# Gathering a row for every step in layer 4 of a graph network, and adding the gathered rows four steps at a time

## Chip, cores and metric

The kernel runs on one core of a Trainium2 chip. The metric is the device time of one execution in microseconds (us); lower is better. A program of this kind is one launch of about 142,000 instructions on five engines (TensorE = PE, VectorE = DVE, ScalarE = ACT, GpSimd = POOL, SyncE = SP), which share the on-chip memory SBUF; TensorE writes its products to PSUM.

## Reference: what is computed

Four graph layers run over 6,250 nodes of 128 features and 106,250 edges that are sorted by their target node. Each normalizes the nodes, computes something per edge from gathered source rows, sums it per target node and adds it to the nodes. The change touches only the fourth, an attention layer with 4 heads of 32 features:

```python
sent = einsum('ef,fhd->ehd', nodes[senders], Ws_k) + Ws_b
e_att = sent + einsum('ef,fhd->ehd', edges, We_k) + We_b
recv = einsum('ef,fhd->ehd', nodes[receivers], Wr_k) + Wr_b
logits = einsum('ehd,do->eho', mish(e_att + recv), attn_w) + attn_b
w = exp(logits - seg_max[receivers])
w = w / segment_sum(w, receivers)[receivers]
out_nodes = segment_sum(w * e_att, receivers)
```

## The kernel before

**Tiles, blocks, steps.** The edges lie in 831 tiles of 128; the nodes in 49 blocks of 128. A step is one (tile, block) pair in which some edge of the tile goes to a node of the block. There are 880 steps, more than tiles, because a tile at the border of two blocks takes part in two steps. Two rows of numbers, made at the start of the program, say for each step which tile (`self.til`, on chip `step_tile`) and which block (`self.blk`, `step_block`) it takes. An engine that needs such a number reads eight at once into registers with one TENSOR_LOAD, at line L780 of `steps` (GIVEN = 8).

**The step loop.** `steps` writes each engine's program as a pipeline: at step r, part p of the engine's list works on step r minus its lag. A number of turns is written out, the rest is a hardware loop of 32 steps (`unit=N`) in this layer. On VectorE the written-out turns are `max(behind + 1, begin)`; `begin` was 3 here.

**Layer 4 (`att_edges`).** First `node_products` makes the table `t_sent` (nodes times Ws) in device memory. Then for each step:

- GpSimd gathers the 128 source rows of a *tile* (not of a step) from `t_sent` into `rows`, a ring of 32 slots (`gather_tiles`, L687). The slot is the tile's number modulo 32. It waits until the tile 32 before is used (for that it reads `steps_of_tile`), and until the gather 8 before has landed; then it raises `order` by one, which tells the others that one more tile is there.
- SyncE loads the edge features and a broadcast row of relative targets.
- VectorE makes the selection matrix `selT` for four steps at once (`select_turned`, L722).
- TensorE forms edge features times We plus `selT` times the receiver rows in PSUM (L1747, L1749), four steps to a bank (`ae_pz`).
- VectorE adds the gathered rows to that: `add_up` at lag 5, one L1800 of 128 columns per step, into the ring `z`. It gets the step's tile number t from `self.til`, waits until `order` has reached t + 1, and reads slot t modulo 32.
- For four steps at once VectorE multiplies with the attention vector (L1807) and ScalarE makes the inverse of mish (five activations, L1717 to L1721); VectorE finishes mish (L1817) and the logit (L1828). For eight steps at once come the mask (L1836), the running maximum (L1841, L814, L817, on TensorE L822, back to VectorE L827) and the exponentials (L1729, L1731).
- VectorE selects (L729) and scales (L1860); TensorE sums per node (L1767); VectorE adds each step's sum to its block (`add_scaled` at lag 32: L836, and L838 at every eighth step).

The index list `idx` that GpSimd gathers with has 128 columns and is refilled by VectorE 16 at a time (L663, from the integers `src_i`, after a wait on `order`).

Of the kernel before, what the change touches and what calls it, by code (L numbers as in the profile page):

```python
# [21 lines left out]
I32 = mybir.dt.int32  # L22
ALU = mybir.AluOpType
# [7 lines left out]
P = 128  # L31
D = 128
U = 16
G = 4
B = U // G
PAD = 64
IDX = 128
BEHIND = 8
TOP = 1023
GIVEN = 8  # L40
# [44 lines left out]
def hold(eng, sem, value, go=None):  # L85

    if isinstance(value, int):
        if value > 0:  # L90
            eng.wait_ge(sem, value)
        return
    eng.wait_ge(sem, value)
    if go is not None:
        eng.wait_ge(go, 1)
# [42 lines left out]
class Program:  # L138
# [527 lines left out]
    def gather_tiles(self, pool, table, rows, R, idx, idx_made, used, gathered, order):  # L666
# [29 lines left out]
        for n in range(max(T - BEHIND, 0), T):  # L696
            pool.wait_ge(gathered[n % U], (n // U + 1) * 16)
            pool.sem_inc(order, 1)

    def four(self, row):  # L700
# [949 lines left out]
    def att_edges(self):  # L1650
# [3 lines left out]
        H, S, F = s.heads3, s.steps, D // s.heads3  # L1654
        Q, R, N = 8, 32, 32
        q = {k: self.sem(f"ae_{k}") for k in ("idx", "selT", "projected", "target", "z", "inverse", "weighed", "mish",
                                              "reduced", "logit", "consts", "exped", "cc", "vals", "sel", "summed",
                                              "added", "ready", "order", "chain")}
        top = self.top_sems("ae")
        gathered = [self.sem(f"ae_gathered{r}") for r in range(U)]  # L1660
        loaded = [self.sem(f"ae_loaded{r}") for r in range(U)]
        landed = [self.sem(f"ae_landed{h}") for h in range(G)]
        with ExitStack() as c:
            at = Arena(self.big, self.hn, self.srcf[:], self.typ[:])
            rows = at.take([P, R, D])
# [5 lines left out]
            zw = at.take([P, G, B * D])  # L1671
            idx = at.take([P, IDX], I32)
            we = at.take([P, D])
# [12 lines left out]
            @block.gpsimd  # L1686
            def _(pool):
                self.gather_tiles(pool, self.t_sent, rows, R, idx, q["idx"], q["z"], gathered, q["order"])

# [82 lines left out]
            def _(dve):  # L1772
                v = nc.vector
                v.tensor_copy(idx[:], self.src[:, 0:IDX]).then_inc(q["idx"], IDX // U)
                dve.wait_ge(q["consts"], 48)
# [13 lines left out]
                def front(at):  # L1789
                    if at.k % U == 0:  # L1790
                        self.refill(dve, at, idx, self.src, q["idx"], q["order"])
                    self.select_turned(dve, at, relrow, landed, selT, q["target"], q["selT"])

                def add_up(at, t):
                    if at.k % B == 0:
                        hold(dve, q["target"], at.n + B)
                        hold(dve, q["summed"], at.n + B - N)
                    h, k = at.k // B % G, at.k % B
                    dve.wait_ge(q["order"], (t & TOP) + 1)
                    v.tensor_tensor(z[:, at.k, 0:D], rows[:, bass.ds(t % R, 1), :].rearrange("p o d -> p (o d)"),  # L1800
                                    psZ[h][:, k * D:(k + 1) * D], ALU.add).then_inc(q["z"], 1)

# [60 lines left out]
                def add(at, b):  # L1863
                    if at.k % 2 == 0:
                        hold(dve, q["summed"], at.n + 2)
                    if at.k % Q == 0:
                        hold(dve, q["cc"], self.batch(at, Q) + 1)
                    j = at.k % 2 * (D + H)
                    self.add_scaled(dve, at, b, Q, self.acc, psO[at.k // 2 % 2][:, j:j + D + H], cc, q["added"])
                self.steps(dve, [(0, front), (5, add_up, self.til), (6, weigh), (13, mish), (14, reduce), (15, logit),  # L1870
                                 (18, row), (19, low), (24, select), (25, scale), (32, add, self.blk)], unit=N,
                           begin=(IDX - 2 * U) // N)

# [127 lines left out]
```

## Time and profile before

| | |
|---|---|
| median of 3 runs | 7790.72 us (7788.81 to 7792.4) |
| the profiled execution | 7792.08 us, of which its span 7790.3 us |
| busy over the whole span | PE 66%, PEld 60%, DVE 55%, ACT 20%, POOL 60% |
| layer 4's step loop | about 6090 to 7751 us of the span |
| busy there (6300 to 6600) | PE 62%, DVE 77%, ACT 48%, POOL 50%; DMA engines 39% |
| granted TensorE clock there | 0.78 of full speed |

The profile is one execution of the program. Its times in the timeline are counted from the start of the span. The start of an instruction minus the start of the one before it on the same engine is what that one cost the engine; the duration of a VectorE instruction is about 0.08 us longer than this, because neighbours overlap. Engine names with a q (DVEq) are the engine's sequencer: register work, waits, branches and register loads, which no busy share counts.

### The profile page before, as it was taken

The numbers are of one execution on the slowest core, as the hardware profiler recorded it, in microseconds if no ns is written. First come the engines' busy times: TensorE is split into PE (matmuls) and PEld (weight loads), VectorE is DVE, ScalarE is ACT, GpSimd is POOL, SyncE is SP. The second block draws the span as 40 slices with busy tenths as digits, with TensorE's granted clock in tenths as the row PEclk, the third lists the DMA queues.
The fourth block names the chain that finished last, engine by engine and source line by source line (L and its number), as shares of the span: only waits on it lengthen the run. The fifth ranks groups of instructions, "written<-read, shape, count | busy, mean of one in ns | idle before, by whom it ended". The sixth has DMA issues, their size and how long they took to land. (4 is left out here: it accounts for less than half of the span.)

```text
span 7790.3 us, 142418 instructions
## 1 busy us (share of the span) xinstructions
PE 5180.1 (66%) x23150; PEld 4695.9 (60%) x23151; DVE 4284.1 (55%) x13580; ACT 1568.6 (20%) x3946; POOL 4708.7 (60%) x4221
## 2 busy tenths in 40 slices
PE   3999999747777655555554187777776666666664
PEld 2988888747777644444444143677775555555554
DVE  6555555565555511111111356666666777777777
ACT  3000000000000022222222054000000544444443
POOL 1766666257777688888888300677776555555452
PEclk9999999955555566656566598555555877777777
DMA  2333333135544366666666702434442433333332
GB/s 69 99 91 87 86 86 86 45 108 137 134 133 133 103 121 108 108 108 108 108 110 107 165 7 99 116 101 103 103 103 75 128 105 102 103 103 103 101 104 66
DMA packets 695311, 791.37 MB, mean 102 GB/s; under 512 B 105040, under 2 KB 463824, under 8 KB 695008
## 3 DMA queue, kind: packets, MB, share of 16 engines
q1 hardware_dynamic: 407344, 472.81, 21.1%
q0 software_dynamic: 233568, 284.24, 20.5%
q10 hardware_dynamic: 54096, 31.69, 1.5%
q14 instruction: 284, 2.33, 0.1%
q8 instruction: 19, 0.31, 0.0%
HBM read 661.46 MB, written 126.85 MB: 101 GB/s over the span
## 5 line engine op out<-in xcount | busy, mean ns | idle before, releaser
L1312 POOL DMA_INDIRECT t_out<-two_sums,aux x880 | 1368.1, 1555 | 301.2 <-issue 177.2
L687 POOL DMA_INDIRECT two_sums<-t_sent,two_sums x831 | 843.6, 1015 | 834.2 <-DVE two_sums L1800 553.9
L687 POOL DMA_INDIRECT aux<-t_rel,aux x831 | 840.9, 1012 | 788.7 <-DVE aux L1174 535.8
L687 POOL DMA_INDIRECT two_sums<-t_gat,two_sums x831 | 825.8, 994 | 582.8 <-DVE h_norm L966 246.5
L1354 PE MATMUL so_pe<-h_norm,aux 128*128 x1760 | 569.4, 426 | 813.0 <-DVE aux L722 813.0
L687 POOL DMA_INDIRECT aux<-t_h,aux x831 | 821.1, 988 | 432.6 <-DVE aux L1174 176.9
L1354 PEld LDWEIGHTS so_pe<-h_norm,aux 128*128 128x128 f32 x1760 | 468.3, 322 | 870.2 <-issue 870.2
L1149 PE MATMUL in_sum_p<-aux 128*128 x1760 | 687.1, 494 | 356.5 <-POOLq L686 303.9
L1149 PE MATMUL rel_sum_p<-aux 128*128 x1760 | 686.8, 494 | 144.0 <-POOLq L686 77.7
L1386 DVE COPY aux<-scatter_rows 128x4 int32 (+1 forms) x220 | 39.9, 182 | 1296.1 <-DMA t_out<-two_sums,aux 1296.1
L903 PE MATMUL ge_po<-h_norm 128*128 128x136 f32 x1760 | 703.9, 505 | 57.7 <-DVE h_norm L966 54.9
L1149 PEld LDWEIGHTS in_sum_p<-aux 128*128 128x128 f32 x1760 | 464.5, 324 | 385.5 <-issue 383.2
L1149 PEld LDWEIGHTS rel_sum_p<-aux 128*128 128x128 f32 x1760 | 465.2, 325 | 167.9 <-issue 162.9
L1363 PE MATMUL so_pc<-two_sums 128*128 128x136 f32 x1760 | 560.9, 421 | 1.5 <-ACT two_sums L1344 1.3
L1164 PEld LDWEIGHTS rel_sum_p<-inverse_counts,two_sums 128*128 128x128 f32 x1760 | 470.7, 328 | 149.4 <-issue 149.0
L1749 PE MATMUL ae_pz<-aux,two_sums 128*128 x1760 | 450.0, 347 | 128.3 <-DVE two_sums L722 127.7
L1767 PE MATMUL ae_po<-two_sums,h_norm 128*128 128x132 f32 x1760 | 475.7, 365 | 77.4 <-DVE acc L836 71.9
L903 PEld LDWEIGHTS ge_po<-h_norm 128*128 128x128 f32 x1760 | 469.9, 328 | 86.6 <-issue 40.0
L887 PE MATMUL ge_pe<-two_sums,ident 128*128 x1760 | 505.8, 361 | 0.7 <-POOLq L686 0.7
L885 PEld LDWEIGHTS ge_pe<-target_scores,two_sums 128*128 128x128 f32 x1760 | 492.2, 335 | 18.5 <-issue 18.2
L1225 DVE TENSOR_TENSOR acc<-acc,in_sum_p 128x135 f32 x880 | 256.0, 291 | 435.4 <-PE in_sum_p L1155 425.8
L1344 ACT ACTIVATE two_sums<-so_pc 128x136 f32<-128x136 f32 x880 | 248.0, 282 | 1163.0 <-PE so_pc L1363 1101.8
(287 smaller groups left out, 11247.6 us busy)
## 6 DMA issues: line engine op xcount, KB each, us to landing
two_sums<-t_relrow SPq DMA_DIRECT2D x660, 256.0 KB
two_sums<-t_srcrow SPq DMA_DIRECT2D x220, 256.0 KB
aux<-t_relrow SPq DMA_DIRECT2D x220, 256.0 KB
aux<-t_srcrow SPq DMA_DIRECT2D x220, 256.0 KB
h_norm<-in_edge_t SPq DMA_DIRECT2D x880, 64.0 KB, 2.4
two_sums<-t_out SPq DMA_DIRECT2D x16, 1700.0 KB, 8.2
t_rel<-aux SPq DMA_DIRECT2D x50, 448.0 KB, 2.5
t_out<-two_sums ACTq DMA_DIRECT2D x8, 1768.0 KB
```

What stands on the lines that cost most here:

```text
L687: nc.gpsimd.indirect_dma_start(rows[:, r % R, :], None, table, bass.IndirectOffsetOnAxis(idx[:, r:r + 1], 0))\
L885: nc.tensor.matmul(e, self.matrix(selT, at.k), self.strg[:, bass.ds(b, 1), :], start=True, stop=False)
L887: nc.tensor.matmul(e, self.ident[:], rows[:, bass.ds(t % R, 1), D:D + H], start=False, stop=True)\
L903: nc.tensor.matmul(psO[at.k % 4][:, 0:D + H], self.matrix(sel, at.k), vals[:, at.k, :], start=True, stop=True).then_inc(q["summed"], 1)
L1149: m = nc.tensor.matmul(o[:, 0:D], self.matrix(sel, at.k), rows[:, bass.ds(t % R, 1), :].rearrange("p o d -> p (o d)"), start=True, stop=True)
L1164: nc.tensor.matmul(psW[k // B][:, (k % B) * 8:(k % B + 1) * 8], self.matrix(selT, k), self.inv[:, bass.ds(b, 1), :], start=True, stop=True ...
L1225: v.tensor_tensor(a, a, psO[at.k % len(psO)][:, 0:width], ALU.add).then_inc(q["added"], 1)
L1312: nc.gpsimd.indirect_dma_start(self.t_out[r % TABLES], bass.IndirectOffsetOnAxis(idx[:, r:r + 1], 0), sums[:, r, :], None, compute_op=ALU. ...
L1354: nc.tensor.matmul(psE[k // B][:, (k % B) * D:(k % B + 1) * D], self.matrix(selT, k), self.hn[:, bass.ds(b, 1), :], start=True, stop=True) ...
L1363: nc.tensor.matmul(psC[at.k % 4][:, 0:136], self.matrix(same, at.k), vals[:, at.k, :], start=True, stop=True).then_inc(q["joined"], 1)
L1749: nc.tensor.matmul(e, self.matrix(selT, at.k), self.aux[:, bass.ds(b, 1), :], start=False, stop=True)\
L1767: nc.tensor.matmul(psO[at.k // 2 % 2][:, j:j + D + H], self.matrix(sel, at.k), z[:, at.k, :], start=True, stop=True).then_inc(q["summed"], 1)
```

## The change

GpSimd now gathers 128 rows for every *step* (880 gathers instead of 831), with the source numbers in step order (`src_f`, which was there already), into slot r modulo 16 of a ring of 16. A step's slot is thus known when the program is written, and neither the tile number nor the counter `order` is needed by VectorE. Four gathers share one semaphore (`gathered[0..3]`), and GpSimd waits only for the slot to be free. `add_up` runs once for four steps, at lag 3 of the last of them, over 512 columns (L1821 in the new file). The index list has 64 columns; its refill casts from float and waits for nothing. VectorE writes out two turns instead of three. In the new file L722, L729, L836, L838, L1807, L1817, L1828, L1860 are L743, L750, L857, L859, L1828, L1838, L1849, L1881.

```diff
--- before.py
+++ after.py
@@ -36,6 +36,7 @@
 PAD = 64
 IDX = 128
 BEHIND = 8
+STEPS_IDX = 64
 TOP = 1023
 GIVEN = 8
 TABLES = 8
@@ -697,6 +698,26 @@
             pool.wait_ge(gathered[n % U], (n // U + 1) * 16)
             pool.sem_inc(order, 1)
 
+    def refill_steps(self, dve, at, idx, idx_made):
+
+        if at.k % U == 0 and not (isinstance(at.n, int) and not STEPS_IDX <= at.n + 2 * U < self.s.steps):
+            self.nc.vector.tensor_copy(idx[:, bass.ds((at.n + 2 * U) % STEPS_IDX, U)],
+                                       self.srcf[:, bass.ds(at.n + 2 * U, U)]).then_inc(idx_made, 1)
+
+    def gather_steps(self, pool, table, rows, idx, idx_made, used, gathered, issued):
+
+        R, N = rows.shape[1], len(gathered)
+
+        def gather(at):
+            if at.k % U == 0:
+                hold(pool, idx_made, at.uses(U) + 1)
+            hold(pool, used, at.n + 1 - R)
+            pool.sem_inc(issued, 1)
+            self.nc.gpsimd.indirect_dma_start(rows[:, at.k % R, :], None, table,
+                                              bass.IndirectOffsetOnAxis(idx[:, at.k:at.k + 1], 0))\
+                .then_inc(gathered[at.k // B % N], 16)
+        self.steps(pool, [(0, gather)], unit=STEPS_IDX)
+
     def four(self, row):
 
         return row.rearrange("p (o n) -> p o n", o=1).broadcast_to([P, B, row.shape[1]])
@@ -1652,16 +1673,16 @@
 
         nc, s, io, go = self.nc, self.s, self.io, self.setup_done
         H, S, F = s.heads3, s.steps, D // s.heads3
-        Q, R, N = 8, 32, 32
+        Q, R, N = 8, 16, 32
         q = {k: self.sem(f"ae_{k}") for k in ("idx", "selT", "projected", "target", "z", "inverse", "weighed", "mish",
                                               "reduced", "logit", "consts", "exped", "cc", "vals", "sel", "summed",
-                                              "added", "ready", "order", "chain")}
+                                              "added", "ready", "issued", "chain")}
         top = self.top_sems("ae")
-        gathered = [self.sem(f"ae_gathered{r}") for r in range(U)]
+        gathered = [self.sem(f"ae_gathered{r}") for r in range(G)]
         loaded = [self.sem(f"ae_loaded{r}") for r in range(U)]
         landed = [self.sem(f"ae_landed{h}") for h in range(G)]
         with ExitStack() as c:
-            at = Arena(self.big, self.hn, self.srcf[:], self.typ[:])
+            at = Arena(self.big, self.hn, self.typ[:])
             rows = at.take([P, R, D])
             z = at.take([P, N, D + H])
             relrow = at.take([P, G, B * P])
@@ -1669,7 +1690,7 @@
             sel = at.take([P, G, B * P])
             ea = at.take([P, U, D])
             zw = at.take([P, G, B * D])
-            idx = at.take([P, IDX], I32)
+            idx = at.take([P, STEPS_IDX], I32)
             we = at.take([P, D])
             lg = at.take([P, 2, Q, H])
             off = at.take([P, S])
@@ -1685,7 +1706,7 @@
 
             @block.gpsimd
             def _(pool):
-                self.gather_tiles(pool, self.t_sent, rows, R, idx, q["idx"], q["z"], gathered, q["order"])
+                self.gather_steps(pool, self.t_sent, rows, idx, q["idx"], q["z"], gathered, q["issued"])
 
             @block.sync
             def _(sp):
@@ -1771,7 +1792,7 @@
             @block.vector
             def _(dve):
                 v = nc.vector
-                v.tensor_copy(idx[:], self.src[:, 0:IDX]).then_inc(q["idx"], IDX // U)
+                v.tensor_copy(idx[:], self.srcf[:, 0:STEPS_IDX]).then_inc(q["idx"], STEPS_IDX // U)
                 dve.wait_ge(q["consts"], 48)
                 v.tensor_copy(attn4[:].rearrange("p (b f) -> p b f", f=F),
                               attn[:].rearrange("p (o f) -> p o f", o=1).broadcast_to([P, B * H, F]))\
@@ -1787,18 +1808,18 @@
                 dve.wait_ge(top["low"], 2)
 
                 def front(at):
-                    if at.k % U == 0:
-                        self.refill(dve, at, idx, self.src, q["idx"], q["order"])
+                    self.refill_steps(dve, at, idx, q["idx"])
                     self.select_turned(dve, at, relrow, landed, selT, q["target"], q["selT"])
 
-                def add_up(at, t):
-                    if at.k % B == 0:
-                        hold(dve, q["target"], at.n + B)
-                        hold(dve, q["summed"], at.n + B - N)
-                    h, k = at.k // B % G, at.k % B
-                    dve.wait_ge(q["order"], (t & TOP) + 1)
-                    v.tensor_tensor(z[:, at.k, 0:D], rows[:, bass.ds(t % R, 1), :].rearrange("p o d -> p (o d)"),
-                                    psZ[h][:, k * D:(k + 1) * D], ALU.add).then_inc(q["z"], 1)
+                def add_up(at):
+                    if at.k % B < B - 1:
+                        return
+                    h, k = at.k // B % G, at.k - B + 1
+                    hold(dve, gathered[h], at.uses(U) * 64 + 64)
+                    hold(dve, q["target"], at.n + 1)
+                    hold(dve, q["summed"], at.n + 1 - N)
+                    v.tensor_tensor(z[:, k:k + B, 0:D], rows[:, k % R:k % R + B, :],
+                                    psZ[h][:].rearrange("p (s d) -> p s d", d=D), ALU.add).then_inc(q["z"], B)
 
                 def weigh(at):
                     if at.k % B == B - 1:
@@ -1867,9 +1888,9 @@
                         hold(dve, q["cc"], self.batch(at, Q) + 1)
                     j = at.k % 2 * (D + H)
                     self.add_scaled(dve, at, b, Q, self.acc, psO[at.k // 2 % 2][:, j:j + D + H], cc, q["added"])
-                self.steps(dve, [(0, front), (5, add_up, self.til), (6, weigh), (13, mish), (14, reduce), (15, logit),
+                self.steps(dve, [(0, front), (3, add_up), (6, weigh), (13, mish), (14, reduce), (15, logit),
                                  (18, row), (19, low), (24, select), (25, scale), (32, add, self.blk)], unit=N,
-                           begin=(IDX - 2 * U) // N)
+                           begin=1)
 
     def output(self):
 
```

**VectorE, first step of the loop's turn.** Before (names in `waits` are those of the semaphores' first users; `kept_61` is the reused `order` counter; an ISA row is a wait or register instruction of the sequencer):

```order
L722 TENSOR_SCALAR two_sums<-two_sums,partition_index 128x512 [waits load_x_29]
L780 ISA
L780 TENSOR_LOAD step_tile
L1799 REGISTER_ALU x2
L1800 ISA [waits kept_61]
L1800 TENSOR_TENSOR two_sums<-two_sums,ae_pz 128x128
L93 ISA
L1817 SCALAR_TENSOR_TENSOR h_norm<-ae_u,h_norm 128x512 [waits p_fetched_32,p_ask_31]
```

The same place in the changed program:

```order
L743 TENSOR_SCALAR two_sums<-two_sums,partition_index 128x512 [waits load_x_29]
L94 ISA
L1838 SCALAR_TENSOR_TENSOR h_norm<-ae_u,h_norm 128x512 [waits p_fetched_32,p_ask_31]
L94 ISA
L750 ISA [waits p_taken_41]
L750 TENSOR_TENSOR two_sums<-iota_row,rel_dst 128x512
L94 ISA
L1881 TENSOR_TENSOR two_sums<-two_sums 128x4x128 [waits p_marked_37]
L801 REGISTER_ALU
L801 TENSOR_LOAD step_block
```

The load of eight tile numbers and a single add have gone from between the selection and mish; the load of the block numbers stays where it was, behind the scale.

**VectorE, third step of a group of eight.** Before, between the running maximum and the next selection:

```order
L836 TENSOR_TENSOR acc<-acc,ae_po 128x132
L1799 REGISTER_ALU x2
L1800 ISA [waits kept_61]
L1800 TENSOR_TENSOR two_sums<-two_sums,ae_pz 128x128
L827 REGISTER_ALU [waits ge_gathered4_96]
L827 TENSOR_SCALAR minus_max<-ae_pm 128x1
L93 REGISTER_ALU
L836 ISA [waits p_stored_42,p_taken_41]
L836 TENSOR_TENSOR acc<-acc,ae_po 128x132
L1799 REGISTER_ALU x2
L1800 ISA [waits kept_61]
L1800 TENSOR_TENSOR two_sums<-two_sums,ae_pz 128x128
```

And now:

```order
L857 TENSOR_TENSOR acc<-acc,ae_po 128x132
L94 ISA
L94 REGISTER_ALU [waits ge_gathered9_101]
L1821 TENSOR_TENSOR two_sums<-two_sums,ae_pz 128x4x128 [waits p_taken_41,load_x_29]
L848 REGISTER_ALU [waits ge_gathered4_96]
L848 TENSOR_SCALAR minus_max<-ae_pm 128x1
L94 REGISTER_ALU
L857 ISA [waits p_stored_42,p_taken_41]
L857 TENSOR_TENSOR acc<-acc,ae_po 128x132
L94 REGISTER_ALU
L857 ISA [waits p_stored_42]
L857 TENSOR_TENSOR acc<-acc,ae_po 128x132
```

One wide add stands where a single one stood, and two block adds (the second waits for the first) now follow each other with nothing between them. The same happens at the seventh step of the eight.

**GpSimd, inside the gather loop.** Before, each gather waits for two things (a used slot, and the landing of the gather 8 before):

```order
L682 REGISTER_ALU
L687 DMA two_sums<-t_sent,two_sums 128x128 [waits p_blank_30,ge_gathered7_99]
L682 REGISTER_ALU
L687 DMA two_sums<-t_sent,two_sums 128x128 [waits p_blank_30,ge_gathered8_100]
L682 REGISTER_ALU
```

And now for one, the used slot:

```order
L94 ISA [waits iotas_26]
L716 DMA two_sums<-t_sent,two_sums 128x128 [waits p_blank_30]
L94 REGISTER_ALU
L716 DMA two_sums<-t_sent,two_sums 128x128 [waits p_blank_30]
L94 REGISTER_ALU
```

The wait for landed gathers has moved from GpSimd to VectorE's wide add.

## Rows read from the trace of the kernel before

**Rows 1.** Busy time by stretch: window, length, then each engine, PEclk, DMA share, GB/s

```profile
6092.00:6120.00 28.00, 14.37 (x89) 13.71 (x90) 18.34 (x37) 9.16 (x14) 21.60 (x22) 0.68 0.82 214
...
6150.00:6300.00 150.00, 93.18 (x546) 84.57 (x546) 124.78 (x362) 77.83 (x131) 106.26 (x104) 0.85 0.44 121
6300.00:6600.00 300.00, 185.85 (x1012) 169.54 (x1013) 231.90 (x667) 143.47 (x240) 151.31 (x150) 0.78 0.39 103
```

**Rows 2.** Groups of instructions, 6200 to 7700: busy, mean ns | idle before, what ended it

```profile
L687 POOL DMA_INDIRECT two_sums<-t_sent,two_sums x749 | 759.4, 1014 | 714.3 <-DVE two_sums L1800 552.1 <-issue 157.3 <-DMA two_sums<-t_sent,two_sums 4.9
...
L1800 DVE TENSOR_TENSOR two_sums<-two_sums,ae_pz 128x128 f32<-128x128 f32 x797 | 226.8, 285 | 200.5 <-issue 179.7 <-POOLq L686 3.2
...
L822 PE MATMUL ae_pm<-running_max,ones 1*128 x198 | 49.2, 315 | 374.1 <-DVE running_max L817 374.1
...
L663 DVE COPY two_sums<-src_i x48 | 8.7, 181 | 85.3 <-issue 84.8 <-POOLq L686 0.5
```

**Rows 3.** VectorE timeline over eight steps: start, duration, instruction, idle before

```profile
6817.97 0.29 DVE L1800 TENSOR_TENSOR two_sums<-two_sums,ae_pz 128x128 f32<-128x128 f32 x1 [1.83 <-issue]
6818.17 0.68 DVE L1817 SCALAR_TENSOR_TENSOR h_norm<-ae_u,h_norm 128x512 f32<-128x512 f32 x1
6818.77 0.69 DVE L729 TENSOR_TENSOR h_norm<-iota_row,rel_dst 128x512 f32<-128x512 f32 x1
...
6822.27 0.29 DVE L836 TENSOR_TENSOR acc<-acc,ae_po 128x132 f32 x1
6822.62 0.29 DVE L1800 TENSOR_TENSOR two_sums<-two_sums,ae_pz 128x128 f32<-128x128 f32 x1
6823.03 0.16 DVE L827 TENSOR_SCALAR minus_max<-ae_pm 128x1 f32 x1
6823.25 0.29 DVE L836 TENSOR_TENSOR acc<-acc,ae_po 128x132 f32 x1
6823.60 0.29 DVE L1800 TENSOR_TENSOR two_sums<-two_sums,ae_pz 128x128 f32<-128x128 f32 x1
6823.82 0.29 DVE L836 TENSOR_TENSOR acc<-acc,ae_po 128x132 f32 x1
6824.03 0.48 DVE L722 TENSOR_SCALAR two_sums<-two_sums,partition_index 128x512 f32<-128x512 f32 x1
6824.43 0.28 DVE L1800 TENSOR_TENSOR two_sums<-two_sums,ae_pz 128x128 f32<-128x128 f32 x1
...
6829.73 0.48 DVE L722 TENSOR_SCALAR two_sums<-two_sums,partition_index 128x512 f32<-128x512 f32 x1
6832.00 0.29 DVE L1800 TENSOR_TENSOR two_sums<-two_sums,ae_pz 128x128 f32<-128x128 f32 x1 [1.78 <-issue]
```

**Rows 4.** Line L780, register loads in layer 4: duration ns min/median/max, first and last start

```profile
L780 SPq TENSOR_LOAD <-step_tile x110: 521/524/752, 6091.2 to 7678.2; - x110
...
L780 DVEq TENSOR_LOAD <-step_tile x109: 1841/1851/1872, 6102.4 to 7692.2; - x109
L780 DVEq TENSOR_LOAD <-step_block x105: 598/604/618, 6135.4 to 7694.7; - x105
```

**Rows 5.** L780 at layer 4's end, step 880, no selection near

```profile
L780 DVEq TENSOR_LOAD <-step_tile x1: 1843/1843/1843, 7718.5 to 7718.5; - x1
```

**Rows 6.** L780, VectorE in the layer 2 sum (lag 4)

```profile
L780 DVEq TENSOR_LOAD <-step_block x111: 594/599/2229, 1627.8 to 2697.1; - x111
```

**Rows 7.** L780, VectorE in the layer 3 sum (lag 10)

```profile
L780 DVEq TENSOR_LOAD <-step_block x111: 1841/1845/1887, 4914.6 to 5996.7; - x111
```

**Rows 8.** VectorE timeline in layer 3: a block add behind another block add

```profile
5430.75 0.29 DVE L1225 TENSOR_TENSOR acc<-acc,rel_sum_p 128x128 f32 x1 [0.21 <-DVE acc L1225]
```

**Rows 9.** VectorE timeline at the loop's back branch

```profile
6725.85 0.17 DVE L663 COPY two_sums<-src_i  x1 [3.29 <-issue]
```

**Rows 10.** GpSimd timeline, a gather that waits for nothing

```profile
6811.54 0.94 POOL L687 DMA_INDIRECT two_sums<-t_sent,two_sums  x1 [0.30 <-issue]
```

**Rows 11.** VectorE timeline, layer 4's first block add (step 32)

```profile
6137.19 0.34 DVE L838 SCALAR_TENSOR_TENSOR acc<-acc,two_sums,ae_po 128x132 f32 x1
```

## The prediction, made before the changed kernel ran

> **What bounds the kernel now.** I read first the busy time by stretch, then the groups of instructions with what ended the idle time before them, then the timeline of VectorE. In the steady stretch of layer 4 (6300 to 6600) VectorE is busy 77%, more than any other engine, and GpSimd 50% [rows 1]. The groups say who waits for whom: GpSimd's gathers wait 552 of 1500 us for VectorE's adds and 5 us for landed gathers, TensorE waits 374 us for VectorE's running maximum, and VectorE's own idle time, 200 us before the add and 85 us before the index copy, is nearly all "issue", that is, no other engine [rows 2]. So VectorE's stream of instructions, with the stalls of its own sequencer, is the time of this layer, and a microsecond taken from it is a microsecond of the kernel until something else catches up.
>
> The timeline shows the stall. One period of eight steps lasts from 6817.97 to 6832.00, 14.03 us. In its middle the selection starts at 6824.03 and the add behind it at 6824.43, 0.40 later. At its end the selection starts at 6829.73 and the add only at 6832.00, 2.27 later [rows 3]. Between those two stands the register load of eight tile numbers, 1851 ns at the median on VectorE; the load of block numbers, once per eight steps too, takes 604 ns [rows 4] and shows no gap, because three wide instructions lie ahead of it in the queue.
>
> **The change on VectorE, per eight steps.** (1) The tile load goes: 2.27 - 0.40 = 1.87 us saved. (2) Eight single adds go. Each costs the interval to the next start, 0.20 (6817.97 to 6818.17), 0.41 (6822.62 to 6823.03), 0.22 (6823.60 to 6823.82) and so on; over the period they make 1.83 us. Two adds over 512 columns come. No row shows an add of 512 columns out of PSUM, so its cost is bounded: not below the 0.60 that an instruction of the same width costs between SBUF tiles (6818.17 to 6818.77), and not above four single ones, 0.80 [rows 3]. I take 0.60, since the single adds out of PSUM have the duration of SBUF ones. That is 1.20. (3) At two places two block adds now follow each other, each of which waits for the one before. In layer 3 such a pair is 0.29 + 0.21 = 0.50 apart [rows 8]; now a block add ahead of an L1800 takes 0.35 (6822.27 to 6822.62) [rows 3]. That adds 2 x 0.15 = 0.30; the bounds are 0 and 0.6. Net of (2) and (3): 1.83 - 1.20 - 0.30 = 0.33 saved. Together 2.20 us of 14.03; at 880 steps, 110 x 2.20 = 242 us.
>
> A page of the Trainium skill would size the add differently. "VectorE: DVE Perf Modes", section on the TRN2 errata, gives 120 + columns cycles at 0.96 GHz out of PSUM: 258 ns for 128 columns and 658 ns for 512, an estimate of 374 ns saved per four. By that, (2) would be 0.75 per eight steps, not 0.63, and the sum 13 us larger.
>
> **What else changes.** VectorE writes out one turn of 32 steps less. Written out (6150 to 6300) it starts 362 instructions in 150 us, in the loop 667 in 300 us [rows 1], 8% fewer per us; for about 60 us of work this costs 5 us. The back branch costs 3.29 us of idle time per turn [rows 9] and stays. The refill of the index list loses its wait; since GpSimd was far behind nothing waited there, so the 85 us before it are branch and issue, and I take 3 us for the instructions that go, bounds 0 and 5. At the start GpSimd gathers at full rate, 22 in 28 us [rows 1], and VectorE had to wait until eight tiles further on had been issued; the first block add, step 32, was at 6137.19 [rows 11]. Now a group needs only its own four gathers landed: some 4 us earlier, bounds 0 and 8.
>
> **What is late next.** The block load stays at lag 32 behind L722, L1817, L729 and L1860. These keep the engine busy for 0.40 + 3 x 0.60 = 2.20 us after the selection starts [rows 3]. The load needs 0.60 plus the queueing of three instructions ahead of it; it stays hidden. This holds only if it stays at 0.60. What makes the other 1.85? Not the row of numbers: SyncE reads the same tile row in 0.52 [rows 4]. Not the selection ahead of it: at step 880, with the last selection 16 instructions back, it took 1843 ns [rows 5]. In layer 3 VectorE reads the *block* row, at lag 10, in 1845 ns [rows 7]; in layer 2, at lag 4, in 599 ns [rows 6]. Reads that begin at a multiple of four numbers (lags 4 and 32) are fast and the others (5 and 10) slow. So the block load should keep its 0.60.
>
> The skill has a rule for this load: "DMA: Bandwidth & Descriptors", latency section, gives about 600 ns as the floor of a tensor_load. With 0.60 for the tile load, (1) would save 0.62 and the sum would be 137 us smaller; the trace has 1851 ns for that very load, and its duration is used.
>
> GpSimd gets 49 more gathers. One that waits for nothing takes 0.94 + 0.30 us [rows 10], on average 1.01 + 0.30 = 1.31 [rows 2]. The loop needs now 1500 / 797 x 8 = 15.06 us per eight steps, refill and branch included [rows 2], and should need 12.9. Eight gathers need 10.5. So GpSimd rises from about half to some 65% busy, and its 880 gathers hide behind VectorE; without that cover they would set the time from 1.6 us each.
>
> VectorE's new wait for four landed gathers has the following behind it on the engine: the wide add, then minus_max (for which ScalarE waits), the block adds, the next selection (for which TensorE waits). It costs nothing if the gathers are there. The add of group m frees the slots of group m + 4, which is needed 16 steps, some 25 us, later; its four gathers are issued within 5.3 us. How long they take to land no row states, but GpSimd waited only 5 us in all for the gather eight before [rows 2], so they land within about 8 x 1.31 = 10.5 us. 15.8 of 25 us: hidden. TensorE has 374 us of waiting for the maximum to give up [rows 2], and each exchange with it keeps its order; nothing there binds. ScalarE is busy 143 of 300 us and the DMA engines 39% [rows 1]; at a pace 1.17 times as fast both stay under 60%.
>
> **Sum.** 242 - 5 + 3 + 4 = 244 us; I take 241, as the last eight-step periods of the drain have fewer adds. The profiled execution took 7792.1 us (span 7790.3 and 1.8 around it) and the median of the runs is 7790.7; 7790.7 - 241 = 7550.
>
> **Rivals.**
>
> *The block load turns slow.* If the long load is a matter of being the first after the selection, or of anything else than where the read begins, the block load takes 1.85. Its cover is 2.20, less some 0.5 until it can start and 0.2 behind it, so 0.4 of each period comes back, 44 us: 7594. If more of it shows, up to 1.25, 7690. For it: the three slow cases I know have mostly a selection ahead. Against it: rows 5 to 7.
>
> *GpSimd becomes the bound.* Each gather has one wait less, but VectorE will be denser, and gathers took 0.94 alone and 1.01 on average. At more than 1.6 us per gather GpSimd sets the pace; at 1.7, 880 gathers from 6090 on end at 7586, with some 45 us of drain and 39 us of output behind them: 7672. Nothing in the rows shows 1.7.
> The skill's "GPSIMD Engine Reference", specifications, says that GpSimd shares its SBUF interface with VectorE, in contention with instructions that read two SBUF inputs; the new wide add reads one of its inputs from PSUM, as the old ones did.
>
> *The ring is too shallow (slower).* Sixteen slots instead of 32: at the wide add (L1821) VectorE would wait for landings. Sixteen steps take 30 us now; the time is lost only from a landing of more than 25 - 5 = 20 us, and the kernel is slower than before from 25 us. At 30 us, sixteen steps would take 36 us, 55 x 6 = 330 us slower: 8120. The 5 us of GpSimd's waits speak against it.
>
> *Nothing changes*, because the stall goes to another issue gap or to TensorE. For TensorE: at half clock it is near the new pace. Against: its 374 us of slack. 7790.
>
> **Chances.** The forecast 0.77, with a range of its own of 7515 to 7595. Its best end is no cost for the pairs of block adds (0.30 x 110 = 33 us) and 8 us at the start in place of 4. Its worst end is half of what 0.80 per wide add (0.40 x 110 = 44 us) and 0.6 for the pairs (33 us) would take together, with the 5 us of small terms gone. The others: slow block load 0.10; GpSimd 0.07; shallow ring 0.03; nothing 0.03. What a measurement of this kernel can tell from no change is about 0.2%, 16 us. Faster 0.94, same 0.02, slower 0.04. The range of 8 in 10 runs from 7515 to 7612 and takes in the milder slow load.
>
> **What the changed profile would show.** Right: in VectorE's timeline the selection is followed after 0.40 by mish at every fourth step, no step_tile load on VectorE in layer 4, a wide add with 0.60 to the next start, pairs of block adds 0.50 apart, a period near 11.8 us; step_block at 0.60; GpSimd's waits on VectorE still there but smaller; TensorE's wait for the maximum near half. Wrong: idle time before L859 (slow block load), idle time before L1821 ended by a DMA (ring), or gathers back to back with 0.30 gaps all through (GpSimd).

## The result, and the profile after

The changed kernel takes 7443.85 us (median of 4 runs, 7443.23 to 7445.96), the kernel before 7790.25 beside it (4 runs). The ratio is 0.9556, 95% interval 0.9539 to 0.9572: 4.4% faster, 346 us where 241 were predicted. The time lies below the predicted range (7515 to 7612).

The busy time by stretch (window, length, then each engine, clock, DMA share, GB/s) answers to [rows 1]:

```profile
6150.00:6300.00 150.00, 102.85 (x651) 91.13 (x649) 140.10 (x354) 89.71 (x154) 113.87 (x112) 0.90 0.53 139
6300.00:6600.00 300.00, 207.83 (x1292) 183.88 (x1291) 279.58 (x697) 179.32 (x304) 210.31 (x204) 0.89 0.50 134
```

VectorE rises from 77 to 93% busy, GpSimd from 50 to 70%. Groups of instructions between 6200 and 7300 (busy, mean ns, idle before and what ended it), beside [rows 2]:

```profile
L716 POOL DMA_INDIRECT two_sums<-t_sent,two_sums x753 | 775.7, 1030 | 325.8 <-issue 209.5 <-DVE two_sums L1821 116.2
...
L1821 DVE TENSOR_TENSOR two_sums<-two_sums,ae_pz 128x512 f32<-128x512 f32 x186 | 126.6, 680 | 2.5 <-issue 0.3
L843 PE MATMUL ae_pm<-running_max,ones 1*128 x186 | 35.0, 255 | 162.8 <-DVE running_max L838 162.8
...
L704 DVE CAST two_sums<-src_f x46 | 12.0, 261 | 8.8 <-issue 8.8
```

The idle time before the add is gone (200.5 to 2.5 us), and so, which the prediction did not have, is that before the index copy (85.3 to 8.8). GpSimd waits for VectorE 116 of 1100 us, and for landed gathers not at all.

VectorE's timeline over the same eight steps as [rows 3] (start, duration, instruction, idle before):

```profile
6810.61 0.68 DVE L1828 TENSOR_TENSOR h_norm<-two_sums,h_norm 128x512 f32<-128x512 f32 x1
...
6812.44 0.29 DVE L857 TENSOR_TENSOR acc<-acc,ae_po 128x132 f32 x1
6812.72 0.69 DVE L1821 TENSOR_TENSOR two_sums<-two_sums,ae_pz 128x512 f32<-128x512 f32 x1
6813.32 0.15 DVE L848 TENSOR_SCALAR minus_max<-ae_pm 128x1 f32 x1
6813.39 0.71 DVE L857 TENSOR_TENSOR acc<-acc,ae_po 128x132 f32 x2
6814.02 0.48 DVE L743 TENSOR_SCALAR two_sums<-two_sums,partition_index 128x512 f32<-128x512 f32 x1
...
6818.97 0.73 DVE L857 TENSOR_TENSOR acc<-acc,ae_po 128x132 f32 x2
6819.61 0.48 DVE L743 TENSOR_SCALAR two_sums<-two_sums,partition_index 128x512 f32<-128x512 f32 x1
6820.01 0.68 DVE L1838 SCALAR_TENSOR_TENSOR h_norm<-ae_u,h_norm 128x512 f32<-128x512 f32 x1
...
6822.08 0.68 DVE L1828 TENSOR_TENSOR h_norm<-two_sums,h_norm 128x512 f32<-128x512 f32 x1
```

The period is 11.47 us (14.03 before; 11.83 predicted). The selection is followed after 0.40, the wide add after 0.60. The only register load left there, beside [rows 4]:

```profile
L801 DVEq TENSOR_LOAD <-step_block x110: 594/598/614, 6125.7 to 7397.2; - x110
```

Now the back branch. VectorE's index copy stands twice in each turn of 32 steps, once right behind the branch. Before:

```profile
6511.88 0.18 DVE L663 COPY two_sums<-src_i  x1 [0.50 <-issue]
...
6543.48 0.17 DVE L663 COPY two_sums<-src_i  x1 [3.06 <-issue]
...
6572.65 0.17 DVE L663 COPY two_sums<-src_i  x1 [0.50 <-issue]
```

After:

```profile
6501.19 0.39 DVE L704 CAST two_sums<-src_f  x1 [0.38 <-issue]
...
6524.69 0.18 DVE L704 CAST two_sums<-src_f  x1
...
6548.40 0.17 DVE L704 CAST two_sums<-src_f  x1 [0.38 <-issue]
```

A turn took 6572.65 - 6511.88 = 60.77 us and takes 47.21. The branch's gap of 3 us is gone. Another view agrees: the queue that carries instructions (packets, MB, share), in the page of before, then of after:

```profile
q14 instruction: 284, 2.33, 0.1%
```
```profile
q14 instruction: 135, 1.11, 0.0%
```

Where the loop of layer 4 begins (the last of MOVE) and ends (the last COMPARE_BRANCH), before and after:

```profile
L792 DVEq COMPARE_BRANCH  x224: 50/56/74, 337.2 to 7692.0; - x112
L792 DVEq MOVE  x5: 36/36/36, 312.5 to 6240.5; - x5
```
```profile
L813 DVEq COMPARE_BRANCH  x225: 50/56/74, 336.7 to 7350.6; - x113
L813 DVEq MOVE  x5: 36/36/36, 312.0 to 6169.7; - x5
```

Before, 24 turns took 1451.5 us, 60.48 each; after, 25 took 1180.9, 47.24 each. That gives the ledger of the two spans (7790.3 and 7441.5, 348.8 apart):

| part | saved, us |
|---|---|
| 24 turns x 13.24 | 318 |
| steps 32 to 95, ahead of before's loop (103.3 and 42.0 + 47.2) | 14 |
| from the loop's end to the last block add (58.3 and 51.1) | 7 |
| from the layer's first instruction to the first block add (47.3 and 43.7) | 4 |
| stages ahead of layer 4 (it starts at 6089.9 and 6084.0) | 6 |

Of the 13.24 of a turn, 4 x 2.56 = 10.24 are the shorter periods and 3.00 stand at the branch and the index copies. The last row of the table need not be the change's: in the eight traces in which everything ahead of layer 4 is the same (before, after, b_lag4, a_body4, a_body1, a_single, a_sel23, a_flat), VectorE begins the layer anywhere from 6084.0 to 6089.9.

### The profile page after: what moved, and what is told of

It reads as the page before. It is cut to its first block and busy times, and to the rows that moved or that the text cites. A ratio compares the mean times of both kernels' runs of the same rounds, so it can differ in the third digit from the quotient of the medians.

```text
span 7441.5 us, 139030 instructions
## 1 busy us (share of the span) xinstructions
PE 5058.4 (68%) x23150; PEld 4563.5 (61%) x23151; DVE 4213.6 (57%) x12924; ACT 1558.1 (21%) x3946; POOL 4765.1 (64%) x4270
## 5 line engine op out<-in xcount | busy, mean ns | idle before, releaser
L716 POOL DMA_INDIRECT two_sums<-t_sent,two_sums x880 | 907.5, 1031 | 465.2 <-issue 344.3
L1770 PE MATMUL ae_pz<-aux,two_sums 128*128 x1760 | 414.1, 322 | 103.4 <-DVE two_sums L743 103.0
L1788 PE MATMUL ae_po<-two_sums 128*128 128x132 f32 x1760 | 417.0, 326 | 97.0 <-DVE acc L857 86.6
```

The lines of the kernel that those rows point to most:

```text
L716: self.nc.gpsimd.indirect_dma_start(rows[:, at.k % R, :], None, table, bass.IndirectOffsetOnAxis(idx[:, at.k:at.k + 1], 0))\
L1770: nc.tensor.matmul(e, self.matrix(selT, at.k), self.aux[:, bass.ds(b, 1), :], start=False, stop=True)\
L1788: nc.tensor.matmul(psO[at.k // 2 % 2][:, j:j + D + H], self.matrix(sel, at.k), z[:, at.k, :], start=True, stop=True).then_inc(q["summed"], 1)
```

## The experiments

**The branch: runs that add to VectorE's loop body or move it.** Between one COMPARE_BRANCH and the next, VectorE's trace has 420 records before and 295 after, one for each instruction of the body. The expectations below leave out the waits that are instructions of their own (EVENT_SEMAPHORE, 53 before, 55 after), and so say 367 and 240. Those waits in one turn of the changed kernel:

```profile
L94 DVEq EVENT_SEMAPHORE  x55: 21/21/50, 6265.2 to 6310.9; - x55
```

In the traces their 367, 240, 368, 272 and 264 are 420, 295, 423, 327 and 315. Theory A: a long body is fetched again at every back branch. Rival B: what stands behind the branch is dear (before, the refill with its wait). First 128 increments more in a turn:

```diff
+                spare = self.sem("ae_spare")
+
                 def front(at):
+                    if at.k < 32:
+                        for _ in range(4):
+                            dve.sem_inc(spare, 1)
                     self.refill_steps(dve, at, idx, q["idx"])
```

> The changed kernel with four increments of a semaphore that nobody waits for at each step of VectorE's layer 4, 128 more instructions in its loop turn of 32 steps (240 become about 368, the length it had in the kernel before); nothing is left out. Theory A (the length of the loop's body decides what the back branch costs): the gap between the branch and the next instruction of VectorE goes from 0.3 to about 3.0 us, 25 times, 68 us or more, and the instruction queue's packets rise from 135 towards 284; the increments themselves add a few tens of ns each, up to 4 us a turn. Together 7520 to 7640. Rival B (the branch was dear because of what stands behind it, the waiting refill of the index tile): the gap stays at 0.3 us and the packets at 135; the time rises by the increments alone, 0 to 100 us.

Measured: 7659.8 us (ratio 0.9827, 0.9807 to 0.9846), above the range expected. The gap is there, and the packets:

```profile
6569.24 0.17 DVE L704 CAST two_sums<-src_f  x1 [3.45 <-issue]
```
```profile
q14 instruction: 258, 2.11, 0.1%
```

A turn takes 55.56 us, 8.35 more; 3.07 of them are the larger gap (3.45 for 0.38), and the 128 increments make 5.28, 0.041 each, more than allowed for. With one increment a step:

> The changed kernel with one increment of an unused semaphore at each step of VectorE's layer 4: 272 instructions in the loop's body instead of 240; nothing is left out. With 128 more (the run before this one) a turn grew by 8.3 us, of which about 3.0 stand at the back branch and 128 x 0.041 = 5.2 at the increments. Theory A (a body is fetched again when it is longer than some size between 240 and 368 instructions): either the gap at the branch is 3 us already (7550) or it isn't (32 x 0.041 x 25 = 33 us for the increments: 7477). Rival (the cost at the branch grows with each instruction): a gap of about 1.1 us, 7495.

Measured: 7560.2 us (0.9702, 0.9685 to 0.9718), 10 from the first of the three.

```profile
6591.54 0.17 DVE L704 CAST two_sums<-src_f  x1 [3.30 <-issue]
```
```profile
q14 instruction: 256, 2.10, 0.1%
```

So 327 instructions pay the full price; it doesn't grow with each one. Then the 128 increments ahead of the loop:

> The changed kernel with the 128 increments ahead of layer 4's loop of VectorE instead of in it, so that the loop's body of 240 instructions lies 128 instructions further on; nothing is left out. If the length of the body decides: the gap at the branch stays at 0.3 us and the time within 10 us of 7444 (128 x 0.041 = 5 us, once). If the place of the body in the instruction stream decides: a gap of 3 us, 7515 to 7530.

Measured: 7460.1 us (0.9575, 0.9559 to 0.9591): 16 more than the changed kernel, the gap at 0.39 and 137 packets, the turn at 47.22. The 16 us lie ahead of the loop: VectorE's first instruction of the layer starts at 6100.2 for 6084.0. The increments take 12.3 of them:

```profile
L1797 DVEq EVENT_SEMAPHORE  x128: 21/21/21, 6087.9 to 6100.1; - x128
```

Most stand 0.093 us apart, twice what I had put; the other 4 us lie in the stages ahead, within the scatter named above. Moving the body by 128 did not bring the gap back.

The traces have a second witness, on GpSimd, where the stall is hidden. Before, its gather loop has 419 instructions in a turn in layers 1 to 4; from the back branch to the next instruction of its sequencer it takes 2.5 to 4.0 us in each of the four. In layer 4 of the changed kernel that body has 197, and it takes 0.3 us. One branch and what follows it, before and after:

```profile
L692 POOLq COMPARE_BRANCH  x1: 55/55/55, 6517.9 to 6517.9; - x1
L692 POOLq FUSED_REGOPS  x1: 68/68/68, 6521.2 to 6521.2; - x1
```
```profile
L813 POOLq COMPARE_BRANCH  x1: 53/53/53, 6532.6 to 6532.6; - x1
L813 POOLq FUSED_REGOPS  x1: 50/50/50, 6532.9 to 6532.9; - x1
```

**The change in two parts.** Places known in advance, but single adds, at lag 4 instead of 3 (from `add_up`):

```diff
+                    h, k = at.k // B % G, at.k % B
+                    if k == 0:
+                        hold(dve, gathered[h], at.uses(U) * 64 + 64)
+                        hold(dve, q["target"], at.n + B)
+                        hold(dve, q["summed"], at.n + B - N)
+                    v.tensor_tensor(z[:, at.k, 0:D], rows[:, at.k % R, :],
+                                    psZ[h][:, k * D:(k + 1) * D], ALU.add).then_inc(q["z"], 1)
```

> The changed kernel with its gather by steps and its fixed places, but the sum with the gathered rows made one step at a time, 4 steps behind (32 adds of 128 columns in a turn instead of 8 of 512, 264 instructions in the loop's body instead of 240); nothing is left out. By the rows, eight adds of 0.20 us take the place of two of 0.60: 0.4 us per eight steps, 110 x 0.4 = 44 us: 7488, and 7560 if the body is too long by then. Theory: nearly all of the gain comes from the places known in advance (no tile load, no waits for the order, a shorter body) and little from summing four at once. Rival: single adds wait for each other and for TensorE as before, 7600 or more.

Measured: 7483.7 us (0.9604, 0.9588 to 0.962). Its rows, and the page's count of instruction packets:

```profile
6565.30 0.17 DVE L704 CAST two_sums<-src_f  x1 [0.38 <-issue]
...
6812.81 0.29 DVE L857 TENSOR_TENSOR acc<-acc,ae_po 128x132 f32 x1
6813.02 0.28 DVE L1820 TENSOR_TENSOR two_sums<-two_sums,ae_pz 128x128 f32<-128x128 f32 x1
```
```profile
q14 instruction: 136, 1.11, 0.1%
```

So the known places are worth 307 of the 346 us and the wide add 40. With 315 instructions there is no gap, with the 327 of a_body1 there is. The two bodies also begin at different places in the program, so these runs do not tell whether the length alone decides. And a block add ahead of a single add now takes 0.21 (6812.81 to 6813.02), not the 0.35 of [rows 3].

**The register load.** Only the lag of before's add is changed:

```diff
-                self.steps(dve, [(0, front), (5, add_up, self.til), ...
+                self.steps(dve, [(0, front), (4, add_up, self.til), ...
```

> The kernel before with one number changed: in layer 4 the adding of the gathered row runs 4 steps behind instead of 5 (the same instructions, one step earlier; nothing is left out). Its register load then reads the tile numbers from a place that is a multiple of four numbers. Theory A (the start of the read decides the price of the load): the 110 loads of VectorE in layer 4 fall from 1.85 to 0.60 us, the eight-step period falls by up to 1.25 us, the time by up to 110 x 1.25 = 137 us, to 7655 to 7710. Rival B (the price belongs to this row or to this engine's turn, not to the start): the loads stay at 1.85 and the time within 15 us of 7790.

Measured: 7713.0 us (0.9897, 0.9881 to 0.9914), 80 less and 3 above the range. The load and the add that it held up:

```profile
L780 DVEq TENSOR_LOAD <-step_tile x110: 594/601/615, 6104.4 to 7640.4; - x110
```
```profile
L1800 DVE TENSOR_TENSOR two_sums<-two_sums,ae_pz 128x128 f32<-128x128 f32 x776 | 220.1, 284 | 119.4 <-PE ae_pz L1749 61.7 <-PE ae_po L1767 19.8 <-issue 19.0
```

The price follows the start, as theory A says. "Issue" fell to 19 us, but one step earlier the add has to wait for TensorE, 82 of 1400 us (61.7 + 19.8), and so 57 of the 137 us did not come. The opposite test moves both rows by one number:

```diff
-PAD = 64
+PAD = 65
```

> The kernel before with both rows of step numbers laid one number later (64 free places in front become 65; nothing else changes and nothing is left out). Theory A: every register load that was at 0.60 because it started at a multiple of four numbers (block numbers of layers 1, 2 and 4, lags 24, 4 and 32) goes to 1.85 us, and those whose lag was 5 or 21 steps (layer 4's and layer 1's tile numbers) go to 0.60; layer 3's (lag 10) stays slow. Layers 1 and 4 then change one slow load for another and end within 30 us of before; layer 2 loses up to 110 x 1.25 = 137 us; the time is 7790 to 7930. Rival B: all loads keep their times, the time stays within 15 us of 7790.

Measured: 7954.3 us (1.0205, 1.0184 to 1.0225), slower and above the range. TensorE's load of layer 4 before, then the loads of layer 4 in this run:

```profile
L780 PEldq TENSOR_LOAD <-step_block x109: 587/591/599, 6093.3 to 7691.1; - x109
```

```profile
L780 SPq TENSOR_LOAD <-step_tile x100: 1663/1668/1902, 6273.8 to 7689.4; - x100
L780 PEldq TENSOR_LOAD <-step_block x98: 1930/1935/1952, 6276.0 to 7688.4; - x98
L780 DVEq TENSOR_LOAD <-step_tile x98: 592/600/626, 6285.1 to 7689.3; - x98
L780 DVEq TENSOR_LOAD <-step_block x94: 1852/1858/1878, 6313.3 to 7690.8; - x94
```

Fast and slow have changed places, and SyncE (0.52 before, [rows 4]) and TensorE pay too. Layer 4 itself starts 183 us late (6272.5 for 6089.9) and the span is 160 us longer, so that in it the trade of one slow load for the other gained 22. By the end of its loop layer 1 had lost 69 us, layer 2 only 2 more, where up to 137 had been put, and layer 3 another 115, where nothing had. The expectation had priced VectorE's loads alone. In layer 3 TensorE's loads went from 0.59 to 1.94 us. VectorE's idle time ahead of its adds there (L1225) went from 318 to 430 us, of which the wait for TensorE rose from 195 to 276 and "issue" from 88 to 137. That TensorE's loads are the cause is argued, not tested.

The same on the changed kernel, in the two layers whose lags were still odd:

```diff
-                (17, select), (21, scale, self.til),
+                (17, select), (20, scale, self.til),
-                    self.steps(dve, [(0, front), (2, weigh), (10, add, self.blk)], begin=begin)
+                    self.steps(dve, [(0, front), (2, weigh), (12, add, self.blk)], begin=begin)
```

> The changed kernel with two lags of VectorE moved in other layers: layer 1's scaling runs 20 steps behind instead of 21, layer 3's adding 12 instead of 10, so that their register loads start at multiples of four numbers too; nothing is left out. Theory A: these two loads fall from 1.85 to 0.60 us as well, up to 137 us in each layer where VectorE is the bound (layer 1 shows 187 us of idle time ahead of this line, layer 3 87 us): 7200 to 7400. Rival B: loads stay as they are, or were hidden: 7430 to 7460.

Measured: 7341.3 us (0.9417, 0.9401 to 0.9433), 102 less. Layer 1's load, then layer 3's ([rows 7]: 1845 ns):

```profile
L801 DVEq TENSOR_LOAD <-step_tile x111: 594/599/852, 203.1 to 1426.7; - x111
```
```profile
L801 DVEq TENSOR_LOAD <-step_block x111: 594/598/611, 4812.2 to 5885.9; - x111
```

Layer 1's last such load starts 100 us earlier than in the changed kernel (1426.7, 1527.1): nearly all of the gain is there. Layer 3's load became fast too, but the loop takes 931 us for 933: the slow one had been hidden. All three lags on the kernel before:

> The kernel before with three lags of VectorE moved (layer 4's adding of rows 5 to 4 steps, layer 1's scaling 21 to 20, layer 3's adding 10 to 12), so that every register load of it starts at a multiple of four numbers; nothing is left out. If the pieces add up: 7793 - 80 (layer 4's, measured alone) - 102 (the other two, measured in the changed kernel) = 7611. Rival: the gains overlap or give something back, 7640 or more.

Measured: 7610.4 us (0.9766, 0.975 to 0.9783). They add up.

**Two adds in a row.**

```diff
-                 (18, row), (19, low), (24, select), (25, scale), (32, add, self.blk)], unit=N,
+                 (18, row), (19, low), (23, select), (25, scale), (32, add, self.blk)], unit=N,
```

> The changed kernel with one lag of VectorE's layer 4 moved: the comparison that makes the selection matrices (L750) runs 23 steps behind instead of 24, so that it stands between two adds into the block sums that otherwise follow each other; nothing is left out. In the trace such adds stand 0.43 us apart, and 0.20 where another instruction is between; there is one such pair in four steps. Theory (the second add waits for the first, a cost of the order and not of the work): 0.2 us per four steps, 220 x 0.2 = 44 us: 7400. Rival (VectorE's free time is taken up by a wait for TensorE): 7430 to 7444.

Measured: 7383.4 us (0.9478, 0.9464 to 0.9493), 60 less. Its timeline:

```profile
6812.08 0.29 DVE L857 TENSOR_TENSOR acc<-acc,ae_po 128x132 f32 x1
6812.29 0.69 DVE L750 TENSOR_TENSOR two_sums<-iota_row,rel_dst 128x512 f32<-128x512 f32 x1
6812.89 0.29 DVE L857 TENSOR_TENSOR acc<-acc,ae_po 128x132 f32 x1
6813.09 0.48 DVE L743 TENSOR_SCALAR two_sums<-two_sums,partition_index 128x512 f32<-128x512 f32 x1
```

Each add now takes 0.20; together a pair took 0.63 (6813.39 to 6814.02 above). The 0.2 us were a wait for the add before. The cost per pair was sized well; of the 16 more, the idle time before the index copies accounts for about 8 (8.0 to 0.3 between 6200 and 7200); the rest stays open.

**Versions that beat both.** The three lags together:

> The changed kernel with the three lags together (selection in layer 4 at 23 steps, layer 1's scaling at 20, layer 3's adding at 12); nothing is left out. If they add up: 7444 - 102 - 44 = 7298, from 7290 to 7345.

Measured: 7278.6 us (0.9344, 0.9331 to 0.9357), a little below. VectorE's layer 4 written out in full:

```diff
-                           begin=1)
+                           begin=28)
```

> The changed kernel with VectorE's layer 4 written out in full, 28 turns and no loop; nothing is left out. The one turn that is written out already took 45.0 us, the turns of the loop 47.2. Theory A (written-out code has no address arithmetic, and its fetch keeps up): 25 x 2.2 = 55 us less, 7390. Rival (fetching straight code stops the engine as the back branch of a long body does, 3 us per 240 instructions): 7500 or more, with idle time of about 3 us at regular places.

Measured: 7381.4 us (0.9477, 0.9462 to 0.9491), 62 less, with 176 instruction packets and no gap of 3 us: straight code showed no such stall. And both:

> The changed kernel with the three lags of the best version so far and VectorE's layer 4 written out in full as well; nothing is left out. If the two gains add up: 7279 - 62 = 7217, from 7205 to 7235. Rival: with VectorE faster, TensorE or GpSimd (1.31 us a gather, 10.5 of the 11.0 us that eight steps would take) sets the pace, and the time stays above 7245.

Measured: 7234.5 us (0.9283, 0.927 to 0.9295), 44 less than without. GpSimd's group between 6000 and 7050:

```profile
L716 POOL DMA_INDIRECT two_sums<-t_sent,two_sums x787 | 811.1, 1031 | 239.9 <-issue 230.8 <-DVE two_sums L1821 9.1
```

GpSimd hardly waits for VectorE any more (9 us); a gather each 1050 / 787 = 1.33 us is its own pace. VectorE still sets the time: between 6100 and 7000 it is busy 890 of 900 us, and the profile shows it waiting 2 us in all, none of it for a gather:

```profile
6100.00:7000.00 900.00, 638.61 (x4269) 563.65 (x4270) 890.30 (x2304) 591.15 (x1005) 694.23 (x676) 0.93 0.56 147
```

But GpSimd is so close that it would be the next bound. Of the 18 us by which the 44 fall short of the 62, 8 are the idle time before the index copies, which the moved selection had already taken away; the rest stays open.

## Why the prediction missed

That VectorE's stream of instructions with its own stalls is the time of the layer was right. One stall of that stream was taken for fixed, one cost was put too high, and the time fell outside the range. Step by step:

- **The tile load, 1.87 us per eight steps: right.** 0.40 from the selection to the next instruction. Why it was slow, argued from [rows 5 to 7], is now shown in both directions, and the block load stayed at 598 ns. The Trainium skill's "Advanced Engine Details and Errata", section on memory cachelines, has 16-byte lines in SBUF, four such numbers; the loads agree as to where a read must start, 0.60 against 1.85 us.
- **The wide add at 0.60: right** (6812.72 to 6813.32). The eight single adds that went made 1.86 by the timeline, not 1.83. The wide add lasts 0.68 and the next instruction starts after 0.60. The Trainium skill's "VectorE: DVE Perf Modes", section on the TRN2 errata, has 658 ns, near the duration; what the engine's stream pays is the 0.60.
- **"Two block adds now follow each other", 0.30 lost: mis-sized.** By the rows of both timelines, the eight block adds took 2.13 us per period and take 2.21, 0.08 more (a pair stands 0.43 apart, not 0.50); and the instruction behind minus_max follows after 0.07 instead of 0.22. That is 0.37 per period, 110 x 0.37 = 41 us. I had taken the 0.35 of a block add ahead of an L1800 as the add's own. With single adds at fixed places it was 0.21: the rest belonged to the add's register and its wait for the order, and went with them.
- **"The back branch costs 3.29 us of idle time per turn [rows 9] and stays": wrong, the largest miss.** It went. With the index copies beside it, it gave 24 x 3.00 = 72 us against 3 predicted; the gap at the branch alone fell from 3.06 to 0.38. The change took 125 instructions out of the loop's body. The prediction priced the load and the adds that went, each at its place in the timeline, but never asked what their number does at the branch. The runs with 32 and with 128 instructions put back brought the gap back, 3.30 and 3.45, and the instruction packets with it. The Trainium skill has this in "Runtime: NRT & Kernel Launch", section on instruction fetch mechanics: a taken branch whose target is not among the two pages of 256 instructions at hand must fetch it first. The traces agree with the stall and with the fetching (284, 256 and 258 packets against 135). What the runs show of the limit is that a body of 315 did not pay and one of 327 did. By that rule the place of a body counts beside its length; whether one of 315 in another place would pay was not tried.
- **The start, 4 us: right** (3.6). The 6 us ahead of layer 4 lie within the scatter named above. One more looped turn cost little, as said.
- **What would be late next: right.** GpSimd 70% busy, where some 65 were put; TensorE's wait for the maximum fell from 374 of 1500 to 163 of 1100 us; no wait for a landed gather. None of the four rivals came.

Of the 105 us between 241 and 346, the branch and the index copies explain 69. The rest of the miss in 24 turns is 24 x 4 x 0.36 = 35, the shorter period. Both together are 104.

The range was too narrow for a reason that can be named: its bounds moved only costs that the change adds and small terms. The stall at the branch, a cost of before with no cause written beside it, was entered as fixed.

## What to carry to other kernels

Every stall in the profile of before that stands at "issue" is a term of the sum until its cause is known: ask whether the change takes that cause away. Count the instructions of a loop's body on the engine that sets the pace; a few more or fewer can cost or give back 3 us per turn. And before restructuring, look for the cheap half: three lags moved gave the old kernel 180 us, and three moved in the new one, two of them the same, gave 165 (7443.9 to 7278.6).

## What the runs showed of the hardware

- A register load of eight numbers takes 0.59 to 0.60 us on VectorE and on TensorE's queue, 0.52 on SyncE, if it starts at a multiple of four numbers, and else 1.85, 1.94 and 1.67 us.
- VectorE's back branch: about 0.4 us of idle time or none with 295 or 315 instructions in the body, 3.1 to 3.5 with 327, 420 or 423. GpSimd's: 0.3 us from the branch to its next instruction with 197, 2.5 to 4.0 with 419.
- Increments of a semaphore stood 0.093 us apart where VectorE had nothing else to do, and lengthened a turn by 0.041 each between its other work: instructions that "count as nothing" don't, by the hundred.
- A block add that waits for the semaphore of the one right before it starts 0.43 us behind it, for 0.20 when another instruction stands between.
